# Macaron transformer layers on one core: all filler products of TensorE taken out

**Trace summary.** The page is one execution under the profiler, slowest core; times in us unless marked ns, Lnnn a source line. Parts: engine busy times, 40 slices in busy tenths (PEclk is TensorE's granted clock), DMA queues, the critical chain, the costliest instruction groups (busy, mean ns, idle before and its releaser), DMA issues. The chain is left out here.

```text
span 1445.7 us, 28280 instructions
## 1 busy us (share of the span) xinstructions
PE 1288.7 (89%) x10866; PEld 777.4 (54%) x10866; DVE 945.8 (65%) x2923; ACT 724.3 (50%) x1245; POOL 439.5 (30%) x763
## 2 busy tenths in 40 slices
PE   6799888999889997899879998899988998889998
PEld 4554554446644565445654456544565445654456
DVE  6896477347973479734897448864498645874257
ACT  3166435744366444664446543475435753457443
POOL 1024101650026500264013630046300472017730
PEclk9899999999999999999999999999999999999999
DMA  3100001000020000100001000020010100011000
GB/s 121 44 2 2 8 23 37 9 9 14 10 52 2 9 18 13 45 1 9 22 9 45 2 9 23 1 52 2 8 30 1 45 1 1 1 52 45 2 2 16
DMA packets 37207, 28.85 MB, mean 20 GB/s; under 512 B 7960, under 2 KB 36304, under 8 KB 37072
## 3 DMA queue, kind: packets, MB, share of 16 engines
q1 hardware_dynamic: 37072, 27.04, 6.9%
HBM read 5.90 MB, written 2.10 MB: 6 GB/s over the span
## 5 line engine op out<-in xcount | busy, mean ns | idle before, releaser
L1009 DVE TENSOR_REDUCE left<-bank 128x4 f32<-128x512 f32 x280 | 184.6, 683 | 29.8 <-PE bank L1273 28.0
L860 ACT ACTIVATE right<-bank 128x512 f32<-128x512 f32 x280 | 158.5, 596 | 82.8 <-PE bank L1383 73.6
L816 ACT ACTIVATE left<-bank 128x512 f32<-128x512 f32 x280 | 160.3, 598 | 78.4 <-PE bank L1294 76.9
L730 POOL TENSOR_SCALAR_AFFINE_SELECT left<-left 128x512 f32<-128x512 f32 (+1 forms) x144 | 83.0, 591 | 330.1 <-ACT left L816 295.9
L1207 PE MATMUL bank<-right,pairs 128*128 128x512 f16 x588 | 158.0, 391 | 13.6 <-DVE right L1088 6.7
L750 POOL TENSOR_SCALAR right<-right 128x1024 f32<-128x1024 f32 x168 | 152.6, 908 | 14.7
L730 POOL TENSOR_SCALAR_AFFINE_SELECT right<-right 128x256 f32<-128x256 f32 (+1 forms) x240 | 99.4, 426 | 151.5 <-ACT right L860 141.9
L1271 PE MATMUL bank<-left 128*128 128x512 f16 (+1 forms) x448 | 118.2, 312 | 29.5 <-DVE left L1009 21.6
L1109 DVE SCALAR_TENSOR_TENSOR right<-bank,right 128x128 f32<-128x128 f32 x448 | 125.9, 343 | 11.8 <-PE bank L1359 6.8
L1409 PE MATMUL bank<-right 128*32 128x256 f32 (+3 forms) x1792 | 133.1, 435 | 0.0
L1359 PEld LDWEIGHTS bank<-ew,right 128*128 128x128 f32 x896 | 114.1, 191 | 27.7 <-DVE right L1098 13.0
(11 more groups left out here) (276 smaller groups left out, 2244.1 us busy)
## 6 DMA issues: line engine op xcount, KB each, us to landing
right<-right SPq DMA_DIRECT2D x168, 64.0 KB, 2.0
left<-left SPq DMA_DIRECT2D x168, 32.0 KB, 1.8
left<-x_dram SPq DMA_DIRECT2D x7, 256.0 KB, 2.9
out_dram<-right SPq DMA_DIRECT2D x7, 256.0 KB, 2.3
left<-left SPq DMA_DIRECT2D x24, 64.0 KB, 2.0
right<-right SPq DMA_DIRECT2D x24, 32.0 KB, 1.9
wo<-wo_dram SPq DMA_DIRECT2D x1, 512.0 KB, 3.8
ew<-ew_dram SPq DMA_DIRECT2D x1, 512.0 KB, 4.2
```

Source lines behind the costliest of these rows:

```text
L730: return pool.affine_select(out=v, in_=v, compare_op=ALU.is_ge, fill=fill, base=0, pattern=[[0, heads], [1, P]], channel_multiplier=-1)
L816: act.activation(h.probs[:, g % 2, u * S:(u + 1) * S], ps[:, :], ACT.Exp).then_inc(h.act, 1)
L860: act.activation(h.wts[:, p % 2, u * S:(u + 1) * S], ps[:, :], ACT.Square, bias=1.0, scale=FEAT ** -0.5).then_inc(h.act, 1)
L1009: dve.tensor_reduce(h.bmax[:, u * NT:(u + 1) * NT], ps[:, :].rearrange("p (b k) -> p b k", k=P), AX.X, ALU.max).then_inc(h.dve, 1)
```

**Old kernel.**

| | before |
|---|---|
| median of 3 runs | 1450.77 us |
| span of the profiled execution (its own time is not among the figures) | 1445.7 us |
| TensorE products busy | 1288.7 us (89%), 10866 records |
| of that, filler products (line 1184) | 107.4 us, 802 records |
| VectorE busy | 945.8 us (65%) |
| ScalarE busy | 724.3 us (50%) |
| GpSimd busy | 439.5 us (30%) |
| mean granted TensorE clock | 0.980 |

**Task.**

```python
x = x + 0.5 * L0_ffn(layernorm(x))    # 128 -> 32 -> 512, gelu, -> 32 -> 128
x = x + L0_attn(layernorm(x))         # 16 heads of 8, causal softmax, layernorm, output product
x = x + 0.5 * L0_ffn(layernorm(x))
x = x + 0.5 * L1_ffn(layernorm(x))    # shared silu-gated FFN + top 2 of 8 gelu experts
x = x + L1_attn(layernorm(x))         # 16 heads, 2nd-order Taylor feature attention, causal, normalised
x = x + 0.5 * L1_ffn(layernorm(x))
return x
```

**Change tried.** The table of filler products becomes empty, so that `warm` issues nothing anywhere. The order of all other instructions and all waits stay.

```diff
-WARM = {
-    ("A1", 0, "up0 1"): 6, ("A2", 0, "down0 0"): 8, ("A1", 0, "low 1"): 6, ("A2", 0, "out0"): 4,
-    ("A1", 0, "down0 2"): 4, ("A1", 1, "norm 0"): 19, ("A1", 1, "low 0"): 4, ("A2", 0, "down0 3"): 4,
-    ("A1", 1, "max 0"): 28, ("B2", 0, "split 2"): 2, ("B2", 0, "router 1"): 6, ("A1", 2, "exp 0"): 2,
...
-    ("B1", 0, "split 0"): 3, ("B2", 6, "split 1"): 7, ("B1", 0, "scale 0"): 5,
-}
+WARM = {}
```

**After the run.** The edit cost 1.8% of the run time.

| | before | after |
|---|---|---|
| median time | 1450.08 us (4 runs, 1449.17 to 1452.67) | 1476.3 us (4 runs, 1472.49 to 1477.02) |
| ratio to before | | 1.0178, 95% interval 1.0159 to 1.0197 |
| profiled execution: own time, span | span 1445.7 us | 1475.85 us, 1474.1 us |
| TensorE products busy | 1288.7 us | 1244.6 us |
| VectorE / ScalarE / GpSimd busy | 945.8 / 724.3 / 439.5 us | 944.6 / 723.8 / 439.7 us |

The account below looks back on a forecast made before the run. The prediction took latency to set the pace, with no engine full. Slow phases of 44 us, about half hidden, leave 22 to 26; net of 8 us coming back, a loss of about 16 gives 1467 us, range 1444 to 1494.

Parts of the forecast that it names:

- Latency sets the pace where the fillers stand: In the densest stretch of 24 us, TensorE has about 10 us of real work and no engine is full.
- Little of the 107.4 us of fillers is on the path; 8 us come back: At the waits, most fillers end before the operands come; what stood longer returns, an estimated 8 us.
- About 25 new slow phases, 30 to 42 us of TensorE time and 8 more for the densest stretch: TensorE at 1.2 GHz after new idles, 1.2 to 1.7 us each; densest 48 us may stay slow throughout, another 8 us.
- A slow phase behind each idle of 2 us or more: Some 14 places gain such an idle, some ten more where shorter fillers join a wait; each costs 1.2 to 1.7 us.
- Half is hidden by VectorE's work and idle time: Across the kernel, about half of 44 us of additional TensorE time is hidden, leaving 22 to 26 us.
- The sum of 44 us: Total additional TensorE time claimed for the new slow phases and the densest 48 us together.
- the 16 forecast: Net loss of the whole kernel in us: 22 to 26 left after hiding, net of 8 that come back.
- The rival that each step pays for starting from idle: After each wait, start 0.15 us after producer's end, not 0.06; with three fillers fewer, 1468 to 1476 us; no chance given.

**Why the kernel became slower, and where the prediction was off.**

**Main cause.** Without filler products TensorE's granted clock falls from 0.980 to 0.929 on average: 1.2 GHz for 212.4 us in place of 59.7. Real products then take up to 1.9 times as long (the two 512-column fp32 products ahead of a feed-forward block 1.91 us in place of 1.04), 52.7 us more in total, and set side by side in the two traces those whose clock did not change take 0.9 us less in all, so the clock accounts for the whole of it. They stand in chains of TensorE, VectorE and ScalarE, and about half of the 52.7 us lengthens the kernel: 1450.1 to 1476.3 us. Two runs tell the clock from idle. With three filler products fewer at every place, most waits ended from idle again but the clock stayed at about 0.965 (about 0.978 with all fillers in the same series), and the kernel took 1452.2 us. With all fillers kept but each on one cell of the array, there was less idle than before, the clock fell to 0.91, and the kernel took 1512.9 us; part of that is fillers that, slowed themselves, end after their operand has come.

**Latency sets the pace where the fillers stand.** The prediction said so of the stretch with the most fillers, where TensorE had 10 us of real work in 24 and no engine was full. Right: from 144 to 192 us VectorE's instructions fall 8.1 us behind, the largest loss in any stretch of that length, at a clock of 0.64 to 0.65. The prediction gave this stretch 8 us of additional TensorE time on top of its other slow phases, for a clock that stays low throughout. The clock was low for about 34 of the 48 us, and the real products of this stretch took 12.3 us more; that the delay of the kernel there is 8 us as well is chance.

**Little of the 107.4 us of fillers is on the path; 8 us come back.** The direction was right, the term too large. With the products taken out that overran in 11 places (34 of 401) the kernel took 1447.4 us, 2.8 us less, of 10.6 us of overrun that the trace shows. Its clock is also a little lower (0.974 in its trace) and its real products take 6.6 us more, so the return alone may be 5 to 6 us, an estimate with half of the 6.6 us on the path. The gain is in the first part of the kernel, where the change itself also gains 2.4 us.

**About 25 new slow phases, 30 to 42 us of TensorE time and 8 more for the densest stretch.** The sum of 44 us was too small against 52.7 measured. The number of phases came out (23 more, 13 to 36), but by luck, as the next step shows. One phase was priced at 1.2 to 1.7 us of work, from a single idle of 2.06 us. The new phases hold 152.7 us of low clock and 52.7 us of additional TensorE time, 6.6 and 2.3 us per additional one. The longest lasts 23.9 us, in the part before 72 us where the clock of 24 us falls to 0.56; before, none passed 6.8 us.

**A slow phase behind each idle of 2 us or more.** This step failed. The prediction counted 14 places with 8 products or more (the table has 13) and ten shorter ones that join a wait. The traces have 7 idles of 2 us or more before and 20 after (without the one at the start), so 13 new ones, and 23 new phases. With the 13 long groups kept and the 50 of seven or fewer out, there are 8 idles of 2 us or more, one more than before, and the kernel took 1469.1 us; the other way round there are 20 and it took 1459.5 us. Short groups carry 18.8 us of the loss and long ones 9.3. In one chain of layernorms and products idles of 1.66, 1.44 and 1.71 us each had slow products behind them, and the clock over that stretch is 0.80. Nor is 2 us always enough: in the trace before, an idle of 2.02 us ends at 723.5 us, and the clock from 720 to 744 us is 1.00.

**Half is hidden by VectorE's work and idle time.** The share was about right: 26.2 us net and the 2.8 us that came back make 29, of 52.7; with 5 to 6 us come back it is 31 to 32. What hid the rest was not measured. The loss of 26.2 us is 10 us more than the 16 forecast, and that is spread over two terms, a return put too high and slow work on the path put too low: about 5 us each if 2.8 us came back, 2 to 3 and 7 to 8 if it was 5 to 6.

The Trainium skill's page "TensorE: Matmul & The Clock Gate", section "Terms", puts the penalty of low clock at about its time times the missing share of the clock. By that, an estimate, 152.7 us more would cost 76 us. The traces here show 52.7 us of additional TensorE time and 26 us of kernel time; TensorE also idles at low clock (real products fill 167 of the 210 us of it inside the span after, 40 of 58 before). The same page of the Trainium skill, section "What's actually happening", says the clock is set by "how busy the PE has been recently". The run with one-cell fillers does not agree if busy is what the profile calls busy: 91% of the span busy with a clock of 0.91, against 89% and 0.980 with full products.

The rival that each step pays for starting from idle does not hold as it was put. In the trace without fillers a product that waited for one semaphore starts 0.05 us after its signal (median of 114 starts from idle), and one with a further wait instruction just ahead 0.135 us after it (51 starts). Without fillers 38 of the 60 places read have this later start where they had not before: 38 times 0.09 us is 3.4 us of 26, an estimate of the most that it can be. The run with three products fewer at every place cannot tell it apart, because it mostly keeps a filler between the two waits.

**What to carry to other kernels.**

Read filler products as a purchase of clock: take the granted clock by stretch, and price their removal by what real work in the same latency-bound stretch would take at 1.2 GHz, not by their own busy time. Gaps of 1.5 us count too, and with many of them they cost more than a few long ones (18.8 against 9.3 us); with three products fewer at every place, which left gaps of mostly 0.5 to 0.9 us in the chains, the kernel lost only 2 us, so here fillers need not reach the operand, and those that run past it can be trimmed (1447.4 us in place of 1450.2). Occupying the engine is not enough: products on one cell of the array left the clock down (0.91) and then stood in the way (1512.9 us).

**What the runs showed of the hardware that was not expected.**

- Filler products of the same count, 128 columns each, held the clock at 1.00 from 144 to 192 us on 128 by 128 cells, and at 0.50 to 0.61 on one cell, with TensorE occupied for 22.66 of 24 us. One cell was the only small size tried, so where between the two the clock starts to hold is open.
- Idle of 1.66, 1.44, 1.47 and 1.71 us within 21 us went with a clock of 0.80 over 24 us; with idle of 0.45 to 0.90 us at three of these points (1.15 us at the first) the real products of this chain ran at full speed. In the kernel before, a single idle of 2.02 us had no slow phase behind it.
- With full fillers gone from short waits only, slow phases went from 13 to 32 and the kernel from 1450.2 to 1469.1 us, though the number of idles of 2 us or more only went from 7 to 8.
- A product that TensorE started from idle began 0.05 us after its signal where it waited for one semaphore, and 0.135 us after it where a second wait had an instruction of its own just ahead (medians of 114 and 51 starts without fillers).
